# Attention stage of a two-layer graph network: the chain of a group in six slots, and shorter last groups

**Profiler page.** How to read it: one execution, slowest core, us unless ns; L and a number is a source line. 1 busy time by engine, 2 the same in 40 slices (tenths; PEclk the granted TensorE clock), 3 DMA queues, 4 the chain that set the end, 5 groups by cost and what they waited for, 6 DMA issues and landing times.

```text
span 2172.8 us, 27467 instructions
## 1 busy us (share of the span) xinstructions
PE 1840.2 (85%) x8742; PEld 1511.9 (70%) x8742; DVE 943.3 (43%) x2462; ACT 479.0 (22%) x929; POOL 1578.5 (73%) x1677
## 2 busy tenths in 40 slices
PE   5998999999999999999657878887878878788885
PEld 4877777877877777778445767666666766666764
DVE  5221212121221212111236666766666766757765
ACT  1221212121211211121202222222222222222221
POOL 6777777777777777777577777777777777777760
PEclk9999999999999999999768888988878988888977
DMA  7555655565555555555345445555545545555540
GB/s 192 164 155 153 158 160 159 150 161 155 159 150 162 161 151 159 160 149 158 97 131 142 133 134 141 143 135 142 135 132 141 143 135 141 141 137 135 144 125 22
DMA packets 299640, 312.03 MB, mean 144 GB/s; under 512 B 190489, under 2 KB 246055, under 8 KB 299496
## 3 DMA queue, kind: packets, MB, share of 16 engines
q0 software_dynamic: 79776, 221.35, 37.0%
q1 hardware_dynamic: 218150, 87.19, 15.3%
q10 hardware_dynamic: 1570, 1.71, 0.3%
HBM read 282.60 MB, written 27.45 MB: 143 GB/s over the span
## 4 chain that ended last, share of the span: by engine, by line
PE 28%; DVE 14%; issue 3%; POOL 3%; ACT 2%; DMA 0%; DVEq 0%; POOLq 0%
PE bank L851 23%; DVE arena L905 3%; POOL arena L757 3%; PE bank L819 2%; PE bank L812 1%; DVE arena L893 1%; DVE bank L991 1%; DVE arena L997 1%; DVE arena L995 1%; ACT L865 1%; DVE arena L1019 1%; DVE arena L1017 1%; DVE bank L1014 1%; ACT bank L873 1%; DVE arena L919 1%
## 5 line engine op out<-in xcount | busy, mean ns | idle before, releaser
L757 POOL DMA_INDIRECT arena<-xp_dram,srcT x831 | 787.6, 948 | 271.4 <-issue 239.8
L256 POOL DMA_INDIRECT arena<-in_x,srcT x831 | 789.0, 949 | 261.8 <-issue 233.0
L851 PE MATMUL bank<-arena 128*128 128x264 f32 x2622 | 733.1, 432 | 40.5 <-DVE arena L905 40.5
L451 PE MATMUL bank<-arena 128*128 128x257 f32 x2622 | 671.3, 395 | 48.6 <-DMA arena<-in_x,srcT 46.9
L851 PEld LDWEIGHTS bank<-arena 128*128 128x128 f32 x2622 | 537.5, 215 | 143.1 <-issue 48.5
L451 PEld LDWEIGHTS bank<-arena 128*128 128x128 f32 x2622 | 487.2, 196 | 126.0 <-DMA arena<-in_x,srcT 62.8
L561 DVE TENSOR_TENSOR arena<-bank,relS 128x300 f32<-128x300 f32 x208 | 97.1, 468 | 516.8 <-PE bank L451 515.3
L905 DVE TENSOR_TENSOR arena<-arena,bank 128x1280 f32<-128x1280 f32 x167 | 244.7, 1465 | 0.0
L387 PEld LDWEIGHTS bank<-v_edge,arena 128*128 128x128 f32 x832 | 115.4, 201 | 8.6 <-issue 2.5
L387 PE MATMUL bank<-v_edge,arena 128*128 128x16 f32 x832 | 105.6, 260 | 2.1 <-DVEq L617 2.1
L893 DVE TENSOR_TENSOR arena<-bank,relS 128x375 f32<-128x375 f32 x167 | 89.9, 539 | 17.7 <-PE bank L851 17.1
(11 more groups left out here) (147 smaller groups left out, 1501.1 us busy)
## 6 DMA issues: line engine op xcount, KB each, us to landing
arena<-in_edge_attr SPq DMA_DIRECT2D x51, 512.0 KB
arena<-adst_dram SPq DMA_DIRECT2D x896, 1.0 KB
arena<-in_x,srcT POOLq DMA_INDIRECT x831, 2.8
arena<-xp_dram,srcT POOLq DMA_INDIRECT x831, 2.8
arena<-seg_dram SPq DMA_DIRECT2D x56, 192.0 KB
xp_dram<-arena SPq DMA_DIRECT2D x49, 132.0 KB
x_bias_dram<-arena SPq DMA_DIRECT2D x49, 128.0 KB, 2.3
x_beta_dram<-arena SPq DMA_DIRECT2D x49, 128.0 KB, 2.8
```

Source lines behind the costliest of these rows:

```text
L256: nc.gpsimd.indirect_dma_start(out=ring[:, r, t % BATCH, 0:D], out_offset=None, in_=x[:, :], in_offset=bass.IndirectOffsetOnAxis(ap=srcT[: ...
L451: last = nc.tensor.matmul(SUM[c % 2][:, 0:D + 1], strips[:, t % STRIPS, at:at + P], ring[:, r, t % BATCH, 0:D + 1], start=(t == OPENS[c]), ...
L757: nc.gpsimd.indirect_dma_start(out=rows[:, t % HELD, :], out_offset=None, in_=xp_dram[:, :], in_offset=bass.IndirectOffsetOnAxis(ap=srcT[: ...
L851: last = nc.tensor.matmul(SUM[c % 2][:, 0:XROW], strips1[:, t % SPAN_TILES, at:at + P], rows[:, t % HELD, :], start=(t == OPENS[c]), stop= ...
```

**Old kernel.**

| what | us |
|---|---|
| median of 3 executions (2171.8 to 2175.24) | 2174.34 |
| the profiled execution | 2175.57 |
| its span in the trace | 2172.8 |
| TensorE busy in the span | 1840.2 |
| VectorE busy | 943.3 |
| ScalarE busy | 479.0 |
| GpSimd busy | 1578.5 |
| first and last start of an attention gather | 1072.2 and 2111.7 |

**Task.**

```python
xp = (x @ W).reshape(n, HEADS, C)
alpha = leaky_relu(a_src[src] + a_dst[dst] + a_edge, 0.2)
m = segment_max(alpha, dst, num_segments=n)
ea = exp(alpha - m[dst])
den = segment_sum(ea, dst, num_segments=n)
out = segment_sum(xp[src] * (ea / (den[dst] + 1e-16))[:, :, None], dst, num_segments=n)
y = layernorm(x + out + bias) * gamma + beta
result = layernorm(x + y)
```

**Modification.** Tiles stay in order. Groups of 15 are kept for the first 810 tiles; the last 21 form groups of 8, 7 and 6, so there are 57 chains in place of 56. Slots are now counted from the first tile of the group that the chain serves. From the logits to the weights they were 4 to 11 of the 15 slots of the group before, and the first weighing stood at 12; now logits stand at slot -8 and the weights, with the first weighing, at -2. The lookup stands three slots ahead of the logits, where it stood one slot ahead. Gathers are counted in batches of which the first of each group has one tile, so the lookahead waits for that tile and not for five. The general branch moves from a block of its own into the end of the attention stage, behind the same flag, and SyncE clears the first stage's semaphores at the start of the stage.

```diff
-        HOT, TURN_HOT, COPY_HOT, LOOK_UP, LOGITS, TURN_LOGITS, SCAN, EXCHANGE, BELOW, POWERS, TURN_BACK, WEIGHTS, WEIGH = \
-            0, 1, 2, 3, 4, 5, 6, 7, 8, 9, 10, 11, 12
+        HOT, TURN_HOT, COPY_HOT, LOOK_UP, LOGITS, TURN_LOGITS, SCAN, EXCHANGE, BELOW, POWERS, TURN_BACK, WEIGHTS = \
+            -14, -13, -12, -11, -8, -7, -7, -6, -5, -5, -3, -2
+        WEIGH_AHEAD, BEFORE = 4, 15
...
+        COUNT = [SPAN_TILES] * ((USED - 21) // SPAN_TILES) + [8, 7, 6]
+        START = [sum(COUNT[:q]) for q in range(len(COUNT))]
...
+            edges_of = [first, first + 1, *range(first + STEP, end, STEP), end]
+            batches += [(a, b - a) for a, b in zip(edges_of, edges_of[1:])]
+            size = STEP if COUNT[q] == SPAN_TILES else -(-COUNT[q] // 2)
+            pieces += [(q, a, min(size, end - a)) for a in range(first, end, size)]
...
-                    if t % STEP == 0:
-                        wait(pool, summed, STEP * (b - SLOTS1 + 1))
+                    if t in batch_at:
+                        n = batch_at[t]
+                        wait(pool, summed, t + batches[n][1] - HELD)
...
-                        gathered_through(first + GROUP - 1)
+                    gathered_through(q, first + size)
...
-                        wait(pe, weighted, SPAN_TILES // STEP * q)
+                        if q:
+                            pe.wait_ge(weighted, pieces_through[q - 1])
...
+                    if q is not None:
+                        keep_weights(q)
+                        weigh(*pieces[piece_at[START[q]]])
+                    n = piece_at.get(t + WEIGH_AHEAD)
+                    if n is not None and pieces[n][1] != START[pieces[n][0]]:
+                        weigh(*pieces[n])
...
+                sp.sem_clear(finished)
...
+                    for p in range(2):
+                        pool.wait_ge(out_stored[p], 16 * ((BLOCKS - p + 1) // 2))
...
+                general_pool(pool)
```

More of the change, by code:

```diff
@@ L223, in gnn_kernel @@
             zeros_out = psem("adst_zeroed")
+            finished = range(blank.num, zeros_out.num + 1)
             block = phase.enter_context(nc.Block())
@@ L699, in gnn_kernel @@
         HELD = STEP * SLOTS1
+        COUNT = [SPAN_TILES] * ((USED - 21) // SPAN_TILES) + [8, 7, 6]
+        START = [sum(COUNT[:q]) for q in range(len(COUNT))]
+        assert sum(COUNT) == USED and HELD % SPAN_TILES == 0
+        FRONTS1 = len(COUNT)
+        batches, pieces = [], []
+        for q in range(FRONTS1):
+            first, end = START[q], START[q] + COUNT[q]
+            edges_of = [first, first + 1, *range(first + STEP, end, STEP), end]
+            batches += [(a, b - a) for a, b in zip(edges_of, edges_of[1:])]
+            size = STEP if COUNT[q] == SPAN_TILES else -(-COUNT[q] // 2)
+            pieces += [(q, a, min(size, end - a)) for a in range(first, end, size)]
+        batch_at = {a: n for n, (a, _) in enumerate(batches)}
+        piece_at = {a: n for n, (_, a, _) in enumerate(pieces)}
+        SEMS1 = 20
+        landed = [16 * sum(size for _, size in batches[n % SEMS1:n + 1:SEMS1]) for n in range(len(batches))]
+        assert all(batches[n + SEMS1][0] - batches[n][0] >= HELD for n in range(len(batches) - SEMS1))
+        pieces_through = [sum(p[0] <= q for p in pieces) for q in range(FRONTS1)]
         QUAD = P // WINDOW
@@ L711, in gnn_kernel @@
         edges = carve(2)
+        behinds = sorted(set(COUNT[:-1]))
+        wraps = carve(len(behinds), P)
         x1_bias_in, x1_beta_in = carve(2, D), carve(2, D)
@@ L729, in psem @@
                 return phase.enter_context(nc.semaphore(name))
-            gathered = [psem(f"gathered1_{r}") for r in range(SLOTS1)]
+            gathered = [psem(f"gathered1_{r}") for r in range(SEMS1)]
             fetched = [psem(f"windows_fetched{p}") for p in range(2)]
-            blank = psem("windows_blank")
+            blank, wraps_made = psem("windows_blank"), psem("wraps_made")
             hot_ready, tr_ready, tr_copied, looked_up = psem("hot_ready"), psem("tr_ready"), psem("tr_copied"), psem("looked_up")
@@ L743, in gnn_kernel @@
             out_stored = [psem(f"out_stored{p}") for p in range(2)]
[L744 to L754, removed]
-                    if t % STEP == 0:
-                        wait(pool, summed, STEP * (b - SLOTS1 + 1))
-                    nc.gpsimd.indirect_dma_start(
-                        out=rows[:, t % HELD, :], out_offset=None, in_=xp_dram[:, :],
-                        in_offset=bass.IndirectOffsetOnAxis(ap=srcT[:, t:t + 1], axis=0),
-                    ).then_inc(gathered[r], 16)
@@ L762, in gnn_kernel @@
[L762 to L835, removed]
-                        wait(pe, weighted, SPAN_TILES // STEP * q)
[L837 to L866, removed]
-                    if c is not None:
-                        act.wait_ge(var1_ready, c + 1)
-                        nc.scalar.activation(sd1[:, c % 2:c % 2 + 1], var1[:, c % 2:c % 2 + 1], ACT.Sqrt).then_inc(sd1_ready, 1)
-                    c = due(t, NORM1)
-                    if c is not None:
-                        act.wait_ge(norm1_ready, c + 1)
-                        nc.scalar.activation(SCALED, y1[:, c % 2, :], ACT.Identity, bias=nmr1[:, c % 2:c % 2 + 1],
-                                             scale=rsd1[:, c % 2:c % 2 + 1]).then_inc(t1_made, 1)
-                    c = due(t, ROOT2)
-                    if c is not None:
-                        act.wait_ge(var2_ready, c + 1)
-                        nc.scalar.activation(sd2[:, c % 2:c % 2 + 1], var2[:, c % 2:c % 2 + 1], ACT.Sqrt).then_inc(sd2_ready, 1)
-                    c = due(t, NORM2)
-                    if c is not None:
-                        act.wait_ge(norm2_ready, c + 1)
-                        wait(act, out_stored[c % 2], 16 * (c // 2))
-                        nc.scalar.activation(result[:, c % 2, :], y2[:, c % 2, :], ACT.Identity, bias=nmr2[:, c % 2:c % 2 + 1],
-                                             scale=rsd2[:, c % 2:c % 2 + 1]).then_inc(result_made, 1)
@@ L1122, in gnn_kernel @@
-        taken[0] = 0
-        acc = carve(3, ACC)
-        nodes, node_row, spare = carve(ACC), carve(XROW), carve(4 * ROWS)
-        tile_index = carve(2).bitcast(i32)
-        at_dst, mixed, best, m_new, m_old, exps = (carve(HEADS) for _ in range(6))
-        found = carve(HEADS + 1)
-        lowest = carve(ACC // P * HEADS)
-        reused = taken[0]
-        node_hot = carve(ACC)
-        taken[0] = reused
-        gx, gxT, gstaged, gz, gx1, gx1T = carve(D), carve(D), carve(3 * P), carve(D), carve(D), carve(D)
@@ new lines, in gnn_kernel, with __init__, psem, number_nodes @@
+            SPAN = 400
+            SPANS = ACC // SPAN
+            assert SPANS * SPAN == ACC
+            BASES = 4 * P
+            class General:
+                def __init__(self, name):
+                    def psem(what):
+                        return sem(f"{name}_{what}")
+                    self.nodes, self.hot, self.row = nodes, node_hot, node_row
+                    self.bases_in, self.bases_f, self.dst_of, self.unit = \
+                        spare[0:1, 3 * ROWS:4 * ROWS].bitcast(i32), spare[0:1, 0:ROWS], spare[:, ROWS:2 * ROWS], spare[:, 2 * ROWS:2 * ROWS + P]
+                    self.iota_ready, self.bases_ready, self.bases_spread = psem("nodes_ready"), psem("bases_ready"), psem("bases_spread")
+                    self.prepared, self.bases_loaded = psem("prepared"), psem("bases_loaded")
+                    self.indexed, self.loaded = psem("tile_indexed"), psem("tile_loaded")
+                    self.hot_ready, self.summed, self.added = psem("hot_ready"), psem("tile_summed"), psem("sums_added")
+                def number_nodes(self):
+                    nc.gpsimd.iota(self.nodes, [[1, ACC]], base=0, channel_multiplier=0,
+                                   allow_small_or_imprecise_dtypes=True).then_inc(self.iota_ready, 1)
+                def load_bases(self, pool):
+                    pool.dma_start(self.bases_in, bases_dram[:, :]).then_inc(self.bases_loaded, 16)
+                def spread_bases(self, pe):
+                    pe.wait_ge(self.bases_ready, 1)
+                    for n in range(0, ROWS, BASES):
+                        width = min(BASES, ROWS - n)
+                        last = nc.tensor.matmul(PS[n // BASES][:, 0:width], self.unit[0:1, 0:P], self.bases_f[:, n:n + width],
+                                                start=True, stop=True)
+                    last.then_inc(self.bases_spread, 1)
+                def prepare(self, dve):
+                    nc.vector.memset(acc[:, :, :], 0.0)
+                    nc.vector.memset(self.unit, 1.0)
+                    dve.wait_ge(self.bases_loaded, 16)
+                    nc.vector.tensor_copy(self.bases_f, self.bases_in).then_inc(self.bases_ready, 1)
+                    dve.wait_ge(self.bases_spread, 1)
+                    for n in range(0, ROWS, BASES):
+                        width = min(BASES, ROWS - n)
```

(215 more changed lines are left out.)

395 lines of the change are left out of this document (164 added, 231 removed).

**Forecast.** The prediction took GpSimd's gathers, one every 1.25 us, as the bound. It summed 9 us less lag, 3 for shorter groups, minus 5 of stalls, plus 2 for the removed block: 9 off 2174, so 2165 us, range 2150 to 2183.

**Outcome.** Slower: a run takes 0.88% more time than it did.

The kernel after takes 2192.09 us (median, 2191.26 to 2192.87) against 2173.07 us before in the same comparison: a ratio of 1.0088, 95% interval 1.007 to 1.0105. It is slower by 19 us.

What follows compares the result with a forecast made beforehand.

Steps and rivals of the forecast that it cites:

- what can be won is the tail: End of the attention stage: gathers still finish near 2115 us, so only the time after them can shrink; 7 us net.
- with some air: Attention stage: TensorE and VectorE keep the gathers' pace with idle time left, busy 244 and 202 of 300 us.
- new stalls: Tail: one more chain, and short groups with only six to eight tiles to hide each chain behind; costs 5 us.
- which takes a wait out: Attention stage: the lookup three slots before the logits removes a wait, making the slower outcome less likely; no size given.
- the other side: Slower outcome: six slots hide scans and exponential worse, TensorE stalls 0.5 us more per group, ending near 2192 us; slower 0.20.
- a loss of 27 less 9 from the tail: Slower outcome's sum: 0.5 us more stall in each of 55 groups loses 27 us, the tail returns 9.
- Seven tiles less lag: Tail: logits 8 tiles ahead instead of 11, waiting for batches 16 tiles in instead of 20; about 9 us gained.
- the shorter last groups: Tail: the last three groups shrink, so the last weights wait for 14 remaining tiles instead of 17; 3 us gained.
- the block taken from the end: End of the span: the general branch's separate block goes; of 9 us after the last activation, 2 us gained.

**Why the prediction was wrong.**

The forecast was 2165 us, faster by 8 or 9, with 2150 to 2183 as the range; 2192 us were measured.

**What set the outcome.** The slots of the chain slowed the pace of TensorE and VectorE. Put alone into the kernel before they made it 2197.3 us against 2169.3 beside it; with the old slots put back into the kernel after it took 2160.4. Within them it is above all the place of the first half: logits and scans came behind the weighing of five tiles and the building of a 0/1 strip in VectorE's order. With logits, transposing and scans moved two slots earlier, ahead of both, and nothing else, the kernel took 2161.8 us, and the stretch from the first to the 46th node block 965.8 us for 996.3. In the kernel after TensorE stood 59.0 us for the logits, before 26.3; in 22.4 of the 32.7 us more VectorE was at that weighing and strip. The move also left three slots in place of one between the scans and the exchange of group edges that TensorE does behind them, and no run separates that from the place; but the wait that it can shorten, the exchange's for the scans, was 11.7 us in the kernel after and 20.1 before.

How the loss passes through TensorE is shown in part only. Of the 31.3 us that the stretch lost, about half is more idle time (190.6 us for 175.7) and half more busy time for the same 3554 products (805.8 us for 789.3). What the move of the first half gave back is all busy time (771.0 us), most of it, by estimate, through a higher granted clock: TensorE was busy at the lower level, 1.2 GHz, for 151 us where it was 206 in the kernel after. For the loss that the slots make by themselves the clock is not the cause: with the new slots put alone into the kernel before, the stretch lost 24.2 us with 189 us busy at the lower level, against 194 before.

**The step that failed: "what can be won is the tail".** It was argued that the gathers, one every 1.25 us without a gap, set the time, and that TensorE and VectorE keep that pace "with some air", busy 244 and 202 of 300 us. That gathers run without a gap shows only that they are not held up, not that others wait for them. Before, the stretch took 965.0 us where the gathers' pace gives 959: the two paces were within 1%. TensorE's idle share was no air, as it and VectorE waited for each other in fixed order. So a slower pace, 25.4 us over the 680 tiles (45 groups of 15) behind the sixth block, 0.56 us a group, went straight into the time, while the last gather started at 2112.4 us, for 2111.7 before. In the sum it is the term "new stalls" that was mis-sized: it was put at 5 us for the tail alone, and the stretch before the tail lost 31.3.

**The wait that was to go.** The lookup stands three slots ahead of the logits, "which takes a wait out". It did: VectorE's 84.4 us for the lookup went. But VectorE then stood 80.5 us for TensorE's products ahead of that strip, 17.1 before: the wait was moved, not removed. Nor does such a wait have to cost anything where it was: with the first half of the chain two slots earlier, and the lookup again one slot ahead of the logits, VectorE stood 98.8 us for the lookup, and the kernel took 2161.8 us. A wait that need not have cost anything was weighed against the loss, and so the chance given to the other side was too small.

**The way to the other side was named, with the right size but other steps.** It gave 0.5 us a group, as scans and exponential would be hidden worse in six slots, and 2192 us; 0.56 us a group behind the sixth block and 2192.1 were measured. That TensorE's and VectorE's own pace would fall behind the gathers was right. The steps were not the ones named: TensorE's wait for the exponential fell from 42.8 to 7.2 us and the one for the scans from 20.1 to 11.7; the one for the logits rose. That the total fits so closely is partly luck, as a loss of 27 less 9 from the tail stands beside a measured loss of 31.3 less 9.0 at the start, 0.6 in the last blocks and 4.7 behind them. Nor was the late weighing to blame: left at its new slot, with the first half of the chain moved alone, the full pace came back.

**The smaller terms.** Seven tiles less lag and the shorter last groups were put at 12 us less 5. Of these the 3 us for the groups were counted twice: the last group begins at tile 825 with six tiles in both kernels, and that its logits wait for 14 remaining tiles in place of 17 comes from their slot, 8 tiles ahead for 11, which is in the 9 us. The last blocks, from the 46th to the 49th, took 51.2 us against 51.8, next to nothing: the kernel after came to the 46th block 22.3 us later behind the same gathers, so the lookahead can hardly have set the lag any more. With the old slots put back they took 47.9. For the block taken from the end 2 us were put; the time from the last division to the end fell by 4.7 (10.6 us, 15.3 before), with the old slots put back by 4.6. A start earlier by 9.0 us wasn't in the sum, and 5.9 of it were gone by the sixth block. That the gathers took them is likely, as VectorE's waits for gathers fall almost all into the first groups (of 15.5 us in all, 3.6 come after 1141 us), but no run shows it.

**What stays open.** Why TensorE was busy longer for the same products in the kernel after than before, and less at the lower clock with the first half earlier, wasn't found; no run moves the slots and holds the clock. Moving the logits alone by one slot gave 2179.5 us, and moving the whole chain by two 2180.0. In the first the wait passed on to the scans (52.4 us). In the second TensorE waited 74.4 us for the one-hot, which had been moved too, and still 46.9 us for the logits, which no longer stood behind weighing and strip; so the place is not all that counts. Whether a chain as dense as this can run at full pace at some other place wasn't found.

**What to carry to other kernels.**

An engine that runs without a gap is a bound only if others wait for it; compare the time that its pace gives for a stretch with the stretch, and read the waits of the others. Where two engines go through fixed orders and wait for each other, a step that one needs early must not stand behind work of the other that could come later; and a long wait on one of them may cost nothing where it stands, so ask which wait the other engine then waits for. Look at what lies between two slots on the other engine, not at the number of slots. A change with several parts is best judged part by part: here three small gains of about 9 us together were hidden by one loss of 24 to 31.

**What the runs showed of the hardware that was not expected.**

The time from the last division to the end of the span was 15.3 and 15.4 us in the two kernels with a separate block for the flagged branch at the end of the program, and 10.6 to 10.7 us in the five without it, though the branch isn't entered and the last activations are the same. No run took the block away alone.
